# A language model's attention and feed-forward layer on one core: attends moved two slots behind the transposes of their unit

## The chip, the cores and the metric

One core of one Trainium2 chip runs the whole program. The metric is the device time of one execution in microseconds, lower is better. Engines in the text: TensorE (PE, with its weight loads PEld), VectorE (DVE), ScalarE (ACT), GpSimd (POOL) and the queue of SyncE (SP).

## What is computed

4 sequences of 1024 token ids, each id below 168, a table of 168 rows of 512, 16 heads of 32:

```python
h = softmax(table, axis=1)[x]                       # [4, 1024, 512]
a = layernorm(h)
q, k, v = (a @ W.T split in 16 heads for W in (Wq, Wk, Wv))
h = h + causal_softmax(q @ k.T / sqrt(32)) @ v @ Wp.T
h = h + layernorm(h) @ ternary(weight).T + bias     # weights rounded to -1, 0, 1 times their mean
```

All rows with the same id are equal before attention. So the kernel computes q, k and v for the 168 ids alone, and the causal softmax becomes one over ids, with the number of times that each id has been seen so far as its weight (kept as a logarithm in `lcount`).

## The kernel before

The scores of id against id, 168 x 168 for each of 16 heads, are made once and stored in DRAM (`score_rows`). Then 32 tiles of 128 tokens go through a pipeline. For a tile, POOL gathers the 128 rows of 16 x 168 scores that its ids name (`rows`, three buffers; L281). DVE adds the log counts of a head and takes the maximum (L577), ACT makes the exponentials (L394), TensorE transposes them by blocks of 128 columns into a PSUM bank of `ring` (L768, function `transpose`), ACT copies the bank to `WT` in SBUF (L387, four buffers), and TensorE multiplies it with the values in `v_blk` (L791, function `attend`) into the banks av0 (heads 0 to 8) and av1 (heads 9 to 15). The 16 x 168 columns are 21 blocks. A unit is four blocks (the sixth unit has one), so a tile is six units, and its 16 heads are dealt to them three at a time (one for the sixth).

The order is written out by slots. Every engine runs one loop over slots n; each slot takes one unit through each stage. Stages have a lag in slots: a unit's maxima and exponentials have lag 0, its transposes LT = 3 (L61), its attends LA = 4. In a slot TensorE (loop at L820) takes four steps; a step attends a block, transposes a block of a later unit and does a share of a projection. The per-tile stages stand at fixed slots counted from the tile's first one:

- O_AT: DVE divides av0 (O0, slot 9) and av1 (O1, slot 10) by the softmax sums into `o32` (L602, L605).
- OT_AT (slot 12): at the slot's end TensorE turns o32 by four transposes (L801, function `turn`) into tl0 or tl1; ACT keeps the f16 part o_hi (L409), and one slot later DVE the rest, o_lo (L612).
- H_AT: the projection with Wp, 4 matmuls in slot 14 and 8 in slot 15 (L816). N_AT (16): DVE adds the probabilities (L622); ST_AT (17): statistics (L628 to L633), POOL's bias addition and power (L321, L325); XN_AT (18): normalize (L640); XT_AT (19): turn, x_hi, and x_lo at 20 (L413, L646).
- Y_AT (22): 8 matmuls with the ternary weights; OUT_AT (23): output row (L654), stored by SP.

So by the slot's number modulo 6, with 32 tiles in flight one after the other: slot 0 has a turn of o32 and slot 1 one of xn; slot 2 has four and slot 3 eight matmuls of Wp; slot 4 has the eight of the ternary weights; slot 5 has none. An attend waits until the copy of its unit is done (L778). A transpose of a unit waits for the exponentials of the unit behind it (L762) and for its ring bank, ACT's copy for the attends of four units back (L386), the first matmul of H for o_lo.

At n == LA TensorE builds the value blocks: `place_values` (L739) multiplies identity with the values, and DVE writes `v_blk` from PSUM, which the attends wait for.

Of the kernel before, what the change touches and what calls it, by code (L numbers as in the profile page):

```python
# [24 lines left out]
def lm_tower_kernel(nc, ids, table, wq_t, wk_t, wv_t, wp_t, wf_t, bias, out, probs_dram):  # L25
# [23 lines left out]
    UNITS = -(-NB // UB)  # L49
# [8 lines left out]
    assert NB * P == H * T and all(last_head[k] - first_head[k] <= 1 for k in range(NB))  # L58


    LT, LA = 3, 4  # L61
    O_AT = (LA + UNITS - 1, LA + UNITS)
    OT_AT = O_AT[1] + 2
    OL_AT = OT_AT + 1
    H_AT = {OL_AT + 1: range(0, 4), OL_AT + 2: range(4, 12)}
    N_AT = OL_AT + 3
# [9 lines left out]
    STEPS = UB  # L76
# [9 lines left out]
    with ctx:  # L86
# [122 lines left out]
        def wait(eng, s, value):  # L209
            if value > 0:  # L210
                eng.wait_ge(s, value)

        def unit_at(n, lag):
            m = n - lag
            return divmod(m, UNITS) if 0 <= m < SLOTS else None

        def tile_at(n, at):
            t, left = divmod(n - at, UNITS)
            return t if left == 0 and 0 <= t < NT else None
# [111 lines left out]
        def _(act):  # L331
# [50 lines left out]
            for n in range(END + 1):  # L382
# [22 lines left out]

                if (t := tile_at(n, OT_AT)) is not None:
                    act.wait_ge(s_ot, t + 1)
# [8 lines left out]
        def _(dve):  # L416
# [147 lines left out]
            for n in range(END + 1):  # L564
# [32 lines left out]
                for b, (h0, h1) in enumerate(((0, HB0), (HB0, H))):  # L597
                    if (t := tile_at(n, O_AT[b])) is not None:
                        s = t % 2
# [58 lines left out]
        def _(pe):  # L658
# [80 lines left out]
            def place_values():  # L739
                pe.wait_ge(s_vt, 4)  # L740
                pe.wait_ge(s_amax, 3)
                pe.wait_ge(s_ln, 2 * TPB)
                for k in range(NB):
                    h0, h1, at = first_head[k], last_head[k], k % 8 * 2 * HD
                    if h0 // HQ == h1 // HQ:
                        spans = [(h0, h1 - h0 + 1, at)]
                    else:
                        spans = [(h0, 1, at), (h1, 1, at + HD)]
                    for h, n, to in spans:
                        mm = nc.tensor.matmul((av[0], av[1], tl[0])[k // 8][:, to:to + n * HD],  # L750
                                              v_t[:, h // HQ, turn_of[k]:turn_of[k] + P],
                                              ident[:, HD * (h % HQ):HD * (h % HQ) + n * HD], start=True, stop=True,
                                              skip_group_check=True)
                    if k % 8 == 7 or k == NB - 1:
                        mm.then_inc(s_vb_ps, 1)

            def transpose(t, u, step):
                m = t * UNITS + u
                if step >= len(blocks[u]):
                    return  # L760
                if step == 0:
                    pe.wait_ge(s_e, t * UNITS + unit_needs[u] + 1)  # L762
                    wait(pe, s_ring_out, m - NRING + 1)
                    if m < NRING:
                        pe.wait_ge(s_s_act, 2 * QUADS)
                        pe.wait_ge(s_s_dve, 2 * QUADS)
                k = blocks[u][step]
                mm = nc.tensor.transpose(ring[m % NRING][:, step * P:step * P + P], rows[:, t % NROW, k * P:k * P + P], ident[:])  # L768
                if step == len(blocks[u]) - 1:
                    mm.then_inc(s_ring_in, 1)  # L770

            def attend(t, u, step):
                m = t * UNITS + u
                if step >= len(blocks[u]):
                    return
                k = blocks[u][step]
                if step == 0:
                    pe.wait_ge(s_ring_out, m + 1)  # L778
                    if m == 0:
                        pe.wait_ge(s_vblk, 11)  # L780
                if k == 0:
                    wait(pe, s_o, 2 * t - 1)
                if k == SPLIT:
                    wait(pe, s_o, 2 * t)
                for s, h in enumerate(range(first_head[k], last_head[k] + 1)):
                    b = 0 if h < HB0 else 1
                    if s == 1 and k != SPLIT:
                        break
                    two = last_head[k] > first_head[k] and k != SPLIT
                    at = V1 * (h - HB0 * b)  # L790
                    mm = nc.tensor.matmul(  # L791
                        av[b][:, at:at + V1 * (1 + two)], WT[:, m % NWT, step, :],
                        v_blk[:, k // UB, k % UB, :, :].rearrange("p s d -> p (s d)")[:, s * V1:(s + 1 + two) * V1],
                        start=(k == 0 or (k == SPLIT and s == 1)), stop=(k == NB - 1 or (k == SPLIT and s == 0)),
                        skip_group_check=True)
                if step == len(blocks[u]) - 1:
                    mm.then_inc(s_av, 1)

            def turn(src, s):
                for c in range(KC):  # L800
                    mm = nc.tensor.transpose(tl[s][:, c * P:c * P + P], src[:, s, c * P:c * P + P], ident[:])  # L801
                return mm
# [4 lines left out]
            def project(t, passes, which, step, ready, done, made_once):  # L807
                s = t % 2
                for k, i in enumerate(which):
                    if k * STEPS // len(which) == step:  # L810
                        if i == 0:
                            pe.wait_ge(ready, t + 1)
                            if t == 0:
                                pe.wait_ge(made_once, KC)
                        c, a, b = passes[i]
                        mm = nc.tensor.matmul(tl[s][:], a[:, s, c, :], b[:, c, :], start=(i == 0), stop=(i == len(passes) - 1))  # L816
                        if i == len(passes) - 1:
                            mm.then_inc(done, 1)

            for n in range(END + 1):  # L820
                if n == LA:
                    place_values()
                    for step in range(STEPS):
                        transpose(0, 1, step)
                for step in range(STEPS):
                    if (u := unit_at(n, LA)) is not None:
                        attend(*u, step)
                    if (u := unit_at(n, LT)) is not None and n != LA:
                        transpose(*u, step)
                    for at, which in H_AT.items():  # L830
                        if (t := tile_at(n, at)) is not None:
                            project(t, wp_passes, which, step, s_olo, s_h, s_wplo)
                    for at, which in Y_AT.items():
                        if (t := tile_at(n, at)) is not None:
                            project(t, wf_passes, which, step, s_xlo, s_y, s_wtern)
                if (t := tile_at(n, OT_AT)) is not None:
                    pe.wait_ge(s_o, 2 * t + 2)
                    wait(pe, s_out, t - 1)
                    if t < 2:
                        pe.wait_ge(s_ln, 2 * TPB)  # L840
                    turn(o32, t % 2).then_inc(s_ot, 1)
                if (t := tile_at(n, XT_AT)) is not None:
                    pe.wait_ge(s_xn, t + 1)
                    turn(xn, t % 2).then_inc(s_xt, 1)
# [27 lines left out]
```

## Time and profile before

| | us |
|---|---|
| median of 3 runs (545.18 to 546.28) | 546.2 |
| the profiled execution | 546.02 |
| its span in the profile | 544.2 |
| busy: TensorE matmuls, weight loads | 461.9, 360.6 |
| busy: VectorE, ScalarE, GpSimd | 370.9, 321.5, 133.8 |
| slots of the loop that transpose | 192 |

The profile is of one execution. A row of its timeline is a start, a duration, the engine and the line, and in brackets the idle time just before it and what ended it. Matmuls are pipelined: a matmul's slice overlaps the next one's, so the distance between starts tells what one costs.

### The profile page before, as it was taken

To read this page: it belongs to the slowest core of one execution; us is meant where nothing else is said; L and a number is where in the kernel's file an instruction comes from. 1 tells how busy PE (TensorE), PEld (TensorE's weight loads), DVE (VectorE), ACT (ScalarE), POOL (GpSimd) and SP (SyncE) were. 2 spreads that over 40 slices of the span, in tenths; PEclk is the share of its full clock that TensorE was granted. 3 is DMA by queue.
4 is the path that set the end of the run, shared out by engine and by line. 5 is a ranking of instruction groups with operands and counts; after the bars stand their busy time and mean duration, and the time that the engine had idled before them with its cause. 6 is when DMAs were issued, how large, how long until landed. Compare 5 with 4: busy or idle time off the path is not lost.

```text
span 544.2 us, 10068 instructions
## 1 busy us (share of the span) xinstructions
PE 461.9 (85%) x3223; PEld 360.6 (66%) x3223; DVE 370.9 (68%) x1525; ACT 321.5 (59%) x820; POOL 133.8 (25%) x157
## 2 busy tenths in 40 slices
PE   3965988988888888888898888888888888888885
PEld 2845877767666666666676676667666667666652
DVE  5543656777777777878777777777777777777653
ACT  5462365566666666666666666666666666666620
POOL 2131100322222222222222222222222222222211
PEclk9995556799999999999999999999999999999998
DMA  8694222233334444443334443333334444441001
GB/s 293 227 306 178 64 101 103 73 114 128 133 136 141 142 141 140 141 142 123 134 127 141 141 139 127 120 119 122 126 131 142 142 140 141 142 141 40 25 34 39
DMA packets 16285, 71.28 MB, mean 131 GB/s; under 512 B 1842, under 2 KB 1874, under 8 KB 12226
## 3 DMA queue, kind: packets, MB, share of 16 engines
q0 software_dynamic: 7520, 52.43, 28.7%
q1 hardware_dynamic: 8714, 18.21, 9.9%
q8 instruction: 26, 0.43, 0.3%
q14 instruction: 25, 0.20, 0.1%
HBM read 58.29 MB, written 12.35 MB: 130 GB/s over the span
## 4 chain that ended last, share of the span: by engine, by line
issue 61%; POOL 21%; PE 13%; DVE 3%; ACT 1%; DMA 1%; POOLq 0%; SPq 0%; DVEq 0%
POOL wq L321 8%; POOL wq L286 5%; POOL rows L281 5%; PE av L791 3%; POOL rstd L325 3%; PE av L694 3%; PE ring L768 2%; PE av L750 2%; PE tl L816 1%; ACT WT L387 1%; DMA tbl<-table 1%; DVE rows L577 1%; PE tl L670 0%; PE ring L718 0%; PE tl L750 0%
## 5 line engine op out<-in xcount | busy, mean ns | idle before, releaser
L791 PEld LDWEIGHTS av<-v_blk,WT 128*128 128x128 f32 x1408 | 230.5, 204 | 122.7 <-ACT WT L387 106.0
L791 PE MATMUL av<-v_blk,WT 128*128 128x66 f32 (+1 forms) x1408 | 241.0, 267 | 54.5 <-ACT WT L387 52.4
L387 ACT COPY WT<-ring 128x512 f32<-128x512 f32 x192 | 102.3, 533 | 176.7 <-PE ring L768 175.3
L768 PE MATMUL ring<-ident,rows 128*128 128x128 f32 x672 | 197.9, 297 | 0.0
L816 PE MATMUL tl<-packed,parts 128*128 128x512 f16 x640 | 195.2, 384 | 2.3 <-DVE parts L646 1.4
L394 ACT ACTIVATE rows<-rows,nb 128x168 f32<-128x168 f32 x512 | 188.0, 430 | 11.3 <-DVE nb L577 11.3
L577 DVE CUSTOM_DVE_ANT_0 rows<-rows,lcount,neg_one 128x168 f32<-128x168 f32 x512 | 174.2, 387 | 10.7 <-DMA rows<-quad_rows,ids_col 10.7
L768 PEld LDWEIGHTS ring<-ident,rows 128*128 128x128 f32 x672 | 138.2, 206 | 10.9 <-ACT rows L394 0.3
L612 DVE TENSOR_TENSOR parts<-tl,parts 128x512 f16<-128x512 f32 x32 | 22.1, 691 | 91.3 <-ACT parts L409 91.3
L816 PEld LDWEIGHTS tl<-packed,parts 128*128 128x128 f16 x640 | 71.9, 113 | 17.6 <-issue 1.6
L321 POOL TENSOR_TENSOR wq<-wv,bias_b 128x512 f32<-128x512 f32 x32 | 42.7, 1333 | 164.5 <-DVE wv L622 154.4
L281 POOL DMA_INDIRECT rows<-score_rows,ids_col x30 | 29.2, 973 | 182.0 <-PE ring L768 181.8
L577 DVE DVE_READ_ACCUMULATOR2_ANT nb<- 128x1 f32 x512 | 42.1, 82 | 0.0
L801 PE MATMUL tl<-ident,wk 128*128 128x128 f32 x256 | 39.8, 280 | 2.6 <-DVE wk L640 1.5
L286 POOL DMA_INDIRECT wq<-probs_by_id,ids_col x32 | 32.7, 1022 | 19.3 <-DMA probs_by_id<-probs 13.4
L654 DVE SCALAR_TENSOR_TENSOR wv<-tl,thr,wq 128x512 f32<-128x512 f32 x32 | 24.0, 751 | 15.8 <-PE tl L816 15.8
L801 PEld LDWEIGHTS tl<-ident,wk 128*128 128x128 f32 x256 | 31.1, 145 | 3.7 <-DVE wk L640 2.0
L646 DVE TENSOR_TENSOR parts<-tl,parts 128x512 f16<-128x512 f32 x32 | 22.1, 690 | 13.2 <-ACT parts L413 13.2
L605 DVE TENSOR_TENSOR wk<-av,rden 128x288 f32<-128x288 f32 x64 | 27.2, 425 | 2.2
L622 DVE SCALAR_TENSOR_TENSOR wv<-tl,down,wq 128x512 f32<-128x512 f32 x32 | 23.8, 743 | 4.5 <-PE tl L816 4.5
L413 ACT CAST parts<-tl 128x512 f16<-128x512 f32 x32 | 18.3, 571 | 7.0 <-PE tl L801 7.0
L628 DVE BATCH_NORM_STATS2 st<-wv 128x6 f32<-128x512 f32 x32 | 22.0, 689 | 0.1
(109 smaller groups left out, 236.2 us busy)
## 6 DMA issues: line engine op xcount, KB each, us to landing
out<-wv SPq DMA_DIRECT2D x32, 256.0 KB, 2.2
quad_rows<-by_id SPq DMA_DIRECT2D x4, 441.0 KB
score_rows<-by_id SPq DMA_DIRECT2D x1, 1764.0 KB
wk<-wk_t SPq DMA_DIRECT2D x1, 1024.0 KB, 6.3
wq<-wq_t SPq DMA_DIRECT2D x1, 1024.0 KB, 8.5
wv<-wv_t SPq DMA_DIRECT2D x1, 1024.0 KB, 10.7
wp<-wp_t SPq DMA_DIRECT2D x1, 1024.0 KB, 12.9
wf<-wf_t SPq DMA_DIRECT2D x1, 1024.0 KB, 14.5
```

The source lines that it names most:

```text
L281: nc.gpsimd.indirect_dma_start(rows[:, t % NROW, :], None, score_rows[:, :], bass.IndirectOffsetOnAxis(ids_col[:, t:t + 1].bitcast(U32), 0 ...
L286: nc.gpsimd.indirect_dma_start(prow[:, t % 2, :], None, probs_dram[:, :], bass.IndirectOffsetOnAxis(ids_col[:, t:t + 1].bitcast(U32), 0)). ...
L321: nc.gpsimd.tensor_tensor(h2b[:, t % 2, :], h2[:, t % 2, :], bias_b[:], ALU.add).then_inc(s_h2b, 1)
L387: nc.scalar.copy(WT[:, m % NWT, 0:nblk, :], ring[m % NRING][:, 0:nblk * P].rearrange("p (a i) -> p a i", i=P)).then_inc(s_ring_out, 1)
L394: ex = nc.scalar.activation(w, w, ACT.Exp, bias=nb[:, n % 4, a:a + 1], scale=-1.0)
L577: mx = nc.vector.tensor_tensor_reduce(w, w, lcount[:, t // TPB, t % TPB, :], neg_one[:, 0:1], BIG, ALU.add, ALU.min, nb[:, n % 4, a:a + 1])
L605: nc.vector.tensor_tensor(o32[:, s, HD * h0:HD * h1].rearrange("p (h d) -> p h d", d=HD), a[:, :, 0:HD], rden[:, s, h0:h1].unsqueeze(2).to ...
L654: nc.vector.scalar_tensor_tensor(out=y[:, s, :], in0=tl[s][:], scalar=thr[:, 3:4], in1=h2b[:, s, :], op0=ALU.mult, op1=ALU.add).then_inc(s ...
L768: mm = nc.tensor.transpose(ring[m % NRING][:, step * P:step * P + P], rows[:, t % NROW, k * P:k * P + P], ident[:])
L791: mm = nc.tensor.matmul(av[b][:, at:at + V1 * (1 + two)], WT[:, m % NWT, step, :], v_blk[:, k // UB, k % UB, :, :].rearrange("p s d -> p ( ...
L801: mm = nc.tensor.transpose(tl[s][:, c * P:c * P + P], src[:, s, c * P:c * P + P], ident[:])
L816: mm = nc.tensor.matmul(tl[s][:], a[:, s, c, :], b[:, c, :], start=(i == 0), stop=(i == len(passes) - 1))
```

## The change

LA becomes 5: attends run two slots behind the transposes of their unit. The slots of O0, OT and all later stages stay; O1 moves from slot 10 to 11, one slot ahead of the turn instead of two. The transposes of unit 1, which TensorE issued behind place_values in slot 4, now stand in that slot in the usual way, ahead of it, and place_values in slot 5.

```diff
--- before.py
+++ after.py
@@ -58,9 +58,9 @@
     assert NB * P == H * T and all(last_head[k] - first_head[k] <= 1 for k in range(NB))
 
 
-    LT, LA = 3, 4
-    O_AT = (LA + UNITS - 1, LA + UNITS)
-    OT_AT = O_AT[1] + 2
+    LT, LA = 3, 5
+    O_AT = (LA + UNITS - 2, LA + UNITS)
+    OT_AT = O_AT[1] + 1
     OL_AT = OT_AT + 1
     H_AT = {OL_AT + 1: range(0, 4), OL_AT + 2: range(4, 12)}
     N_AT = OL_AT + 3
@@ -820,12 +820,10 @@
             for n in range(END + 1):
                 if n == LA:
                     place_values()
-                    for step in range(STEPS):
-                        transpose(0, 1, step)
                 for step in range(STEPS):
                     if (u := unit_at(n, LA)) is not None:
                         attend(*u, step)
-                    if (u := unit_at(n, LT)) is not None and n != LA:
+                    if (u := unit_at(n, LT)) is not None:
                         transpose(*u, step)
                     for at, which in H_AT.items():
                         if (t := tile_at(n, at)) is not None:
```

TensorE, the turn from slot 4 to slot 5 of a tile late in the program (ring0 to ring3 are the banks that transposes fill, L816 the projection, L791 the attends). Before:

```order
L816 MATMUL tl0<-packed,parts 128x512 x2
L791 MATMUL av0<-v_blk,WT 128x66
L768 MATMUL ring3<-ident,rows 128x128
L816 MATMUL tl0<-packed,parts 128x512 x2
L791 MATMUL av0<-v_blk,WT 128x33
L768 MATMUL ring0<-ident,rows 128x128
L791 MATMUL av0<-v_blk,WT 128x66
L768 MATMUL ring0<-ident,rows 128x128
L791 MATMUL av0<-v_blk,WT 128x66
```

and with the change:

```order
L816 MATMUL tl0<-packed,parts 128x512 x2
L768 MATMUL ring3<-ident,rows 128x128
L816 MATMUL tl0<-packed,parts 128x512 x2
L768 MATMUL ring3<-ident,rows 128x128
L816 MATMUL tl0<-packed,parts 128x512 x2
L791 MATMUL av0<-v_blk,WT 128x33
L768 MATMUL ring0<-ident,rows 128x128
L791 MATMUL av0<-v_blk,WT 128x66
L768 MATMUL ring0<-ident,rows 128x128
L791 MATMUL av0<-v_blk,WT 128x66
```

Before, the first attend behind the last L816 is of the unit whose transposes (ring3) stand just ahead. With the change it is of the unit in ring2, and the slot of eight L816 has one attend instead of four.

TensorE at the start, behind the last matmuls of place_values (L750). Before:

```order
L750 MATMUL tl0<-ident,v_t 128x32
L768 MATMUL ring1<-ident,rows 128x128 x4
L791 MATMUL av0<-v_blk,WT 128x33
L791 MATMUL av0<-v_blk,WT 128x66 x3
L791 MATMUL av0<-v_blk,WT 128x33
L768 MATMUL ring2<-ident,rows 128x128
L791 MATMUL av0<-v_blk,WT 128x66
```

and with the change:

```order
L750 MATMUL tl0<-ident,v_t 128x64 x3
L750 MATMUL tl0<-ident,v_t 128x32
L791 MATMUL av0<-v_blk,WT 128x33
L768 MATMUL ring2<-ident,rows 128x128
L791 MATMUL av0<-v_blk,WT 128x66
L768 MATMUL ring2<-ident,rows 128x128
L791 MATMUL av0<-v_blk,WT 128x66
```

The four transposes to ring1 have moved ahead of place_values, and the first unit's attends now have transposes of unit 2 between them.

VectorE, slots 4 and 5 (L577 maxima, L602 and L605 with 7 and 224 columns O1, L622 the stage N, L628 to L633 statistics, L654 output). Before:

```order
L577 ISA rows,nb<-rows,lcount,neg_one 128x168
L577 ISA nb 128x1
L602 RECIPROCAL rden<-av 128x7
L605 TENSOR_TENSOR wk<-av,rden 128x224
L622 SCALAR_TENSOR_TENSOR wv<-tl,down,wq 128x512
L577 ISA rows,nb<-rows,lcount,neg_one 128x168
L577 ISA nb 128x1
L628 BN_STATS st<-wv 128x6
L630 BN_AGGR mv<-st 128x2
L633 TENSOR_SCALAR vs<-mv 128x1
```

and with the change:

```order
L577 ISA rows,nb<-rows,lcount,neg_one 128x168
L577 ISA nb 128x1
L622 SCALAR_TENSOR_TENSOR wv<-tl,down,wq 128x512
L577 ISA rows,nb<-rows,lcount,neg_one 128x168
L577 ISA nb 128x1
L602 RECIPROCAL rden<-av 128x7
L605 TENSOR_TENSOR wk<-av,rden 128x224
L628 BN_STATS st<-wv 128x6
L630 BN_AGGR mv<-st 128x2
L633 TENSOR_SCALAR vs<-mv 128x1
```

O1 has moved from ahead of L622 to between the single maximum of slot 5 and the statistics.

## Rows read from the trace of the kernel before

**Rows 1.** The page: engines' busy time, and the clock in 40 slices.
```profile
PE 461.9 (85%) x3223; PEld 360.6 (66%) x3223; DVE 370.9 (68%) x1525; ACT 321.5 (59%) x820; POOL 133.8 (25%) x157
...
PEclk9995556799999999999999999999999999999998
```

**Rows 2.** Waits: us in total, times, longest; the last row of 59 to 92 us alone.
```profile
PEld av L791 <- ACT WT L387: 106.0, 158, 1.1
...
PE av L791 <- ACT WT L387: 52.4, 149, 0.7
...
PEld av L791 <- ACT WT L387: 7.1, 8, 1.1
```

**Rows 3.** Stretches: busy us (instructions) by engine, PEclk, DMA share, GB/s.
```profile
300.95:315.31 14.36, 12.72 (x93) 9.85 (x94) 10.29 (x45) 9.27 (x25) 3.83 (x4) 1.00 0.40 133
...
89.96:522.50 432.54, 382.78 (x2784) 297.56 (x2783) 314.90 (x1309) 275.48 (x711) 112.79 (x117) 0.99 0.37 126
```

**Rows 4.** Timeline, all engines, end of a slot 5 (start us, us, engine, line).
```profile
313.79 0.28 PE L768 MATMUL ring<-ident,rows 128*128 128x128 f32 x1
...
314.36 0.28 PE L768 MATMUL ring<-ident,rows 128*128 128x128 f32 x1
...
314.67 0.59 ACT L387 COPY WT<-ring 128x512 f32<-128x512 f32 x1 [0.52 <-PE ring L768]
...
315.31 0.41 PE L791 MATMUL av<-v_blk,WT 128*128 128x33 f32 x2 [0.68 <-ACT WT L387]
...
315.56 0.31 PE L768 MATMUL ring<-ident,rows 128*128 128x128 f32 x1
```

**Rows 5.** Timeline of PE in the same tile: split block, projections.
```profile
301.80 0.28 PE L768 MATMUL ring<-ident,rows 128*128 128x128 f32 x1
...
302.28 0.31 PE L768 MATMUL ring<-ident,rows 128*128 128x128 f32 x1
...
306.50 0.38 PE L816 MATMUL tl<-packed,parts 128*128 128x512 f16 x1
...
306.89 0.38 PE L816 MATMUL tl<-packed,parts 128*128 128x512 f16 x1
...
307.24 0.31 PE L768 MATMUL ring<-ident,rows 128*128 128x128 f32 x1
...
307.82 0.27 PE L768 MATMUL ring<-ident,rows 128*128 128x128 f32 x1
...
308.36 0.27 PE L768 MATMUL ring<-ident,rows 128*128 128x128 f32 x1
```

**Rows 6.** Timeline of PE at half clock: last T, turn, next first T.
```profile
82.27 0.45 PE L768 MATMUL ring<-ident,rows 128*128 128x128 f32 x1
...
83.84 0.46 PE L768 MATMUL ring<-ident,rows 128*128 128x128 f32 x1
```

**Rows 7.** Timeline of ACT and DVE in that tile, slot 0 to 1.
```profile
302.62 0.58 ACT L387 COPY WT<-ring 128x512 f32<-128x512 f32 x1 [1.39 <-PE ring L768]
303.10 1.08 ACT L394 ACTIVATE rows<-rows,nb 128x168 f32<-128x168 f32 x3
...
304.09 0.57 ACT L409 CAST parts<-tl 128x512 f16<-128x512 f32 x1
...
304.69 0.69 DVE L612 TENSOR_TENSOR parts<-tl,parts 128x512 f16<-128x512 f32 x1 [2.94 <-ACT parts L409]
```

**Rows 8.** Timeline of DVE: O1 and the row behind it, slot 4.
```profile
309.88 0.20 DVE L602 RECIPROCAL rden<-av 128x7 f32<-128x7 f32 x1
...
310.43 0.74 DVE L622 SCALAR_TENSOR_TENSOR wv<-tl,down,wq 128x512 f32<-128x512 f32 x1
```

**Rows 9.** Timeline of PE at the start, behind place_values.
```profile
56.74 1.09 PE L768 MATMUL ring<-ident,rows 128*128 128x128 f32 x4
57.67 2.31 PE L791 MATMUL av<-v_blk,WT 128*128 128x33 f32 x10
```

**Rows 10.** Stretch in which the clock fell, columns as in rows 3.
```profile
97.00:98.00 1.00, 0.98 (x5) 0.99 (x6) 0.96 (x2) 0.30 (x1) 0.00 (x0) 0.53 0.00 0
```

## The prediction

> **How I name things.** A slot's number is meant modulo 6, "slot 0" to "slot 5". T is one transpose of a block, A one attend, O0 and O1 the two evacuations of the attends, H and Y one wide matmul of the two projections, turn the four transposes at the end of slots 0 and 1. This kernel's measurement can tell some 0.2% (1 us) from no change.
>
> **What bounds the kernel now.** I read the page first. TensorE's matmuls are busy for 85% of the span, its weight loads for 66%, and its clock is at half in slices 4 to 6 and full or nearly so from slice 9 on [rows 1]. Then the waits: of all that TensorE waits for, one thing is large, the attends' weight loads waiting for ScalarE's copy WT<-ring, 106.0 us in 158 times; the same wait counted on the matmuls is 52.4 us [rows 2]. The stretches give the rhythm: one tile of six slots takes 14.36 us at full clock, in which DVE works 10.29 us and ScalarE 9.27 us; and 30 tiles take 432.54 us [rows 3]. The timeline at the end of slot 5 shows the wait itself: last T at 314.36, the copy at 314.67, the next slot's first A at 315.31, only 0.05 us after the copy's end, its first T at 315.56 [rows 4]. So the loop that sets the pace is TensorE's work of a slot, then a copy of about 0.6 us under which nothing of TensorE is left to do, six times in a tile, less where projections cover it.
>
> **What the slot is worth without the wait.** Prices are starts against starts, inside slots, where nothing waits. T+A: two steps from 313.79 to 314.36, 0.285 each [rows 4]. Among the projections [rows 5]: H to H across one A 0.39; T to T across two H 0.54. With the three I solve: H 0.215, T 0.11, A 0.175. The first A of a unit has 33 columns: H, A, T takes 0.35, so it costs 0.135. The block that is split into two calls takes 0.48 from T to T, 0.195 more than a plain one. From T across a turn and a first A to the next T takes 1.57 at half clock [rows 6], 0.785 at full, so a turn costs 0.54. A tile has 21 T (2.31), 15 plain A (2.63), six first ones (0.81), the split (0.20), 20 H and Y (4.30) and two turns (1.08): **11.32 us** of TensorE's work that nobody interrupts. The other 3.04 of the 14.36 are the wait; the weight loads' 106.0 us over 32 tiles are 3.3, which agrees.
>
> Here the choice of the row decides. Counted on the matmuls the wait is 52.4 us, 1.6 a tile, since a matmul's slice covers the draining of what is in the array. The Trainium skill (Perfetto Trace Analysis, section Identifying the Most-Contended Engine) says that busy time of matmuls misleads, because pipelined instructions look smaller in the trace, and that the weight loads' busy share tells the headroom. By the matmul rows the sum would end about 52 us below the kernel before, by the weight loads about 106 below. My step prices use neither and side with the second.
>
> **The change, part by part.**
> 1. *Attends one slot later.* In slot n TensorE attends unit n-5 while it transposes unit n-3. The copy of n-5 was released at the end of slot n-2, so a whole slot (the shortest is 1.1 us) covers its 0.6 us. All 3.04 us a tile go. The buffers allow it: the copy into WT waits for the attend of four units back, which lies two slots behind it, and a transpose for the copy of four units back. Nothing is added but one slot at the end.
> 2. *What is late next.* I follow two chains from the last T of a slot. (a) The first T of a slot waits for the exponentials that ScalarE makes two slots earlier, behind that slot's copy: last T to copy 0.34, copy to exponentials 0.48 [rows 7], three of them 1.08, and some 0.1 to the T: 2.0. TensorE's own work from the last T of slot 4 to the first T of slot 0 is 0.11+0.43+0.135, three steps of 0.285, and 0.11+0.135: 1.78. It waits **0.22** in slot 0. In other slots there is more work between. (b) H of slot 2 waits for DVE's o_lo, behind ScalarE's o_hi, behind slot 0's exponentials: 0.34, 0.48, 0.99 to o_hi, 0.60 to o_lo, its 0.69 and 0.05 [rows 7]: 3.15. TensorE needs 0.785, then 1.05 (three steps and the split), 0.785 and 0.11: 2.73. It waits **0.42** in slot 2. Together 0.64: the new period is **12.0 us**, 2.36 less. Bounds for what comes after: none of it (11.32, if the starts overlap better) and twice it with a little more (12.8). I take 12.0, because each link has its own row.
> 3. *O1 a slot later on DVE*, now behind N and ahead of the statistics of slot 5. It costs DVE 0.55 [rows 8], as before; DVE's 10.29 still fit 12.0 and it has 2.94 us of idle ahead of o_lo in each tile [rows 7], so this is hidden in the steady part: 0. Were that idle gone, it would be 0.55 a tile at most. The turn of slot 0 follows O1 by more than a slot's work. O0 keeps its slot and its distance to its attends.
> 4. *Start.* Unit 1's four transposes, 1.09 us, go ahead of place_values and push it and DVE's value blocks back by 1.4 (with 0.3 for their own exponentials). Behind it they are gone, and so is the slot of attends with no transposes between (2.31 us for ten records, [rows 9]; eight of them are that slot's); the first T of slot 5 comes about 0.5 earlier. Up to the clock's rise the old wait takes 7.1 us in 8 times [rows 2], at half clock. I give back 0.6 for chain (a), as ScalarE also prepares weights there. Net gain 7.0.
> 5. *End.* H of the last tile but one now shares its slot with four attends instead of one: three A, 0.53. In the tail nothing hides O1 in front of the statistics and the output that the last turn waits for: 0.55. Loss 1.1.
> 6. *Queues.* ScalarE's, POOL's and SP's lists of work are the same; the gathers of rows are asked for by the transposes, whose slot stays, and are due nine slots later. They come as much sooner as the tile is shorter: 0.
>
> **The sum.** The profiled execution took 546.02 us, span 544.2, and the median of the three runs is 546.2, so the two agree. 544.2 - 7.0 - 30 x 2.36 (70.8) + 1.1 = 467.5; with the 1.8 outside the span 469.3, and I add 0.7 for tiles in which DVE also mends the logarithms. **470 us.**
>
> **The rivals.**
> - *The next chain takes more.* ScalarE's order (copy, exponentials, o_hi) or DVE's is longer than its links, and 0.8 us more a tile is lost: 12.8, 30 x 0.8 = 24 more, **494 us**. The matmul rows' reading gives the same end (546 less 52). For it: two chains already lie 0.22 and 0.42 beyond TensorE's work, and margins of other chains are some tenths. Against: both engines have over 1.7 us of free time a tile.
> - *More comes back.* The chains fit and the period is 11.32: 20 less, and the clock rises some us sooner: **448 us**. Against: the chains' links are measured.
> - *Slower: the clock.* Between the last Y of slot 4 and the first H of slot 2 TensorE does only A, T and turns. In the kernel before the clock once fell to 0.53 in such a stretch, at 97 us [rows 10]. If it fell so in every tile, the 4.6 us of that stretch would take 9.2, the chains' 0.64 would be hidden, and the period would be 15.9: +1.56 x 30 = 47, so **588 us**. It decides from 3.0 us of such work (14.36 less 11.32) at half clock per tile. Against: over 30 tiles the mean is 0.99 with the waits in place, and the tile shown has 1.00 [rows 3]; without waits the stretch is shorter and denser. The Trainium skill (TensorE: Matmul & The Clock Gate, section PE-mode transpose) says that transposes do not count as TensorE being busy and do not bring the full clock; by it a stretch of transposes is in danger at any density. The steady tiles, where transposes and turns are 2.4 of those 4.6 us, do not bear it out, the one fall at 97 us might.
> - *The wait only moves*: the attends wait for something of ScalarE's all the same, and the time is **546 us**. The order shows no such thing: the copy is two slots back.
>
> **How the numbers follow.** Forecast 0.66, more lost to the next chain 0.18, more comes back 0.12, the clock 0.03, no change 0.01. The likeliest is 470. The range reaches to the values of the two neighbours, 448 to 495, and so holds the forecast (0.66) and about half of each neighbour (0.15): 0.81. Faster by over 0.2%: 0.96; within: 0.01; slower: 0.03.
>
> **What would show it.** In the profile after, the wait of the weight loads of av for WT falls from 106 us to a few; the period of a tile, first A of slot 3 to the same, is 12.0; ring's weight loads in slot 0 wait 0.2 to 0.3 for the exponentials and tl's in slot 2 0.4 for o_lo; DVE's idle ahead of o_lo shrinks from 2.9 to under 1.5; the first H comes 7 us sooner. I am wrong if a new wait of 1 us or more stands in each tile, if the clock is under 0.95 after 120 us, or if the period is over 12.8.

## The result and the profile after

The changed kernel takes **470.1 us**, median of four runs (469.36 to 472.11), against 546.24 us (545.18 to 546.31) of the kernel before on the same chip: a ratio of 0.862 [0.859, 0.864]. Its profiled execution has a span of 467.6 us, so 76.6 less than the 544.2 before. Times are compared between fast runs, and one execution of a later version (ScalarE's o_hi first), 769.6 us where its other three took 456 to 458, is left out of its ratio with its cause unknown. The page, engines and clock:

```profile
PE 423.9 (91%) x3223; PEld 358.7 (77%) x3223; DVE 373.9 (80%) x1525; ACT 318.4 (68%) x820; POOL 136.1 (29%) x157
...
PEclk9997558979999999999999999999999999999998
```

The work of the weight loads is the same (358.7 us, 360.6 before, [rows 1]); the span around it is shorter. The half clock of the start has shrunk from three slices to two. A second, shorter fall, which was in slice 8 before (0.7, [rows 1]), now stands in slice 9. The waits of the whole span, largest of TensorE and what feeds it:

```profile
DVE parts L612 <- ACT parts L409: 33.4, 31, 2.0
...
PEld tl L816 <- DVE parts L612: 18.4, 31, 2.0
...
PE tl L816 <- DVE parts L612: 12.5, 31, 1.8
PEld ring L768 <- ACT rows L394: 11.0, 6, 9.2
```

The attends' wait for the copy, 106.0 us in 158 times [rows 2], is no longer in the list. In its place H waits for o_lo, 31 times and some 0.5 us each; nearly all of the last row, 9.2 us of 11.0, is one wait at the start. The stretches (busy us and instructions by engine, PEclk, DMA share, GB/s) of the start, of 30 tiles, of the last 15 of them, and of one tile:

```profile
90.00:98.00 8.00, 5.97 (x27) 4.65 (x28) 7.89 (x32) 2.81 (x8) 2.19 (x2) 0.61 0.60 203
73.00:74.00 1.00, 1.00 (x8) 1.00 (x7) 1.00 (x6) 0.27 (x1) 0.00 (x0) 0.50 0.00 0
74.00:75.00 1.00, 1.00 (x8) 1.00 (x7) 0.26 (x2) 0.88 (x3) 0.00 (x0) 0.62 0.00 0
78.32:445.24 366.92, 352.00 (x2784) 299.74 (x2783) 320.78 (x1325) 273.65 (x714) 114.94 (x117) 0.99 0.43 149
265.41:445.24 179.83, 175.12 (x1397) 149.32 (x1396) 153.68 (x644) 135.96 (x354) 55.63 (x57) 1.00 0.42 145
256.25:268.27 12.02, 11.69 (x94) 9.95 (x93) 10.39 (x45) 9.19 (x25) 3.90 (x4) 1.00 0.45 157
```

The steady period is 179.83 / 15 = 11.99 us, where 12.0 was forecast and 14.36 stood before [rows 3]; the tile shown takes 12.02, and only the last of the 15 is shorter. Over all 30 tiles the mean is 12.23, because the first of them run through the 90 to 98 us stretch, where PE has gaps and the clock is half again. The timeline of one tile from the end of slot 4 to the first H of slot 2 holds both chains:

```profile
258.36 0.59 ACT L387 COPY WT<-ring 128x512 f32<-128x512 f32 x1 [0.77 <-PE ring L768]
...
258.59 0.31 PE L791 MATMUL av<-v_blk,WT 128*128 128x33 f32 x2
...
259.62 0.28 PE L768 MATMUL ring<-ident,rows 128*128 128x128 f32 x1
...
259.98 0.33 PE L768 MATMUL ring<-ident,rows 128*128 128x128 f32 x1
...
261.21 0.59 ACT L387 COPY WT<-ring 128x512 f32<-128x512 f32 x1 [0.35 <-PE ring L768]
...
261.69 1.09 ACT L394 ACTIVATE rows<-rows,nb 128x168 f32<-128x168 f32 x3
...
262.68 0.57 ACT L409 CAST parts<-tl 128x512 f16<-128x512 f32 x1
...
263.28 0.69 DVE L612 TENSOR_TENSOR parts<-tl,parts 128x512 f16<-128x512 f32 x1 [1.17 <-ACT parts L409]
...
263.39 0.31 PE L768 MATMUL ring<-ident,rows 128*128 128x128 f32 x1
...
264.03 0.39 PE L816 MATMUL tl<-packed,parts 128*128 128x512 f16 x1 [0.34 <-DVE parts L612]
```

The copy of 258.36 now runs with an attend starting in the middle of it, at 258.59. From the last T of slot 5 (259.62) to the first T of slot 0 (259.98) are 0.36 us where 0.245 (a T and a first A) is TensorE's own: chain (a) costs 0.12. From the last T of slot 1 (263.39) to H (264.03) are 0.64 us where H elsewhere follows T after 0.11 (T at 258.05, H at 258.16): chain (b) costs 0.53. The rows of chain (b) from the copy to H are the ones predicted: 0.48 to the exponentials, 0.99 to o_hi, 0.60 to o_lo, 0.75 to H. They add up to 3.14 with the 0.32 in front, 3.15 by forecast; what came out shorter is TensorE's own way, 2.61 us (T at 260.89 to T at 263.39, and 0.11) where 2.73 was forecast.

The start, first the maximum of unit 0 and then PE's first H of the program:

```profile
43.09 0.40 DVE L577 CUSTOM_DVE_ANT_0 rows<-rows,lcount,neg_one 128x168 f32<-128x168 f32 x1 [9.64 <-DMA rows<-quad_rows,ids_col]
```

```profile
76.94 0.39 PE L816 MATMUL tl<-packed,parts 128*128 128x512 f16 x1 [0.38 <-DVE parts L612]
```

and then a stretch of the timeline in which TensorE waits as nowhere later:

```profile
87.24 1.36 POOL L321 TENSOR_TENSOR wq<-wv,bias_b 128x512 f32<-128x512 f32 x1 [9.46 <-issue]
87.52 1.63 DVE L561 SCALAR_TENSOR_TENSOR packed<-wf,thr,packed 128x512 f16<-128x512 f32 x1
88.57 1.04 POOL L325 TENSOR_TENSOR rstd<-vs,neg_half 128x1 f32<-128x1 f32 x1
89.64 0.55 DVE L640 TENSOR_SCALAR wk<-wv,mv,rstd 128x512 f32<-128x512 f32 x1 [0.49 <-POOL rstd L325]
...
90.24 0.65 PE L801 MATMUL tl<-ident,wk 128*128 128x128 f32 x4 [3.12 <-DVE wk L640]
...
92.23 0.68 DVE L612 TENSOR_TENSOR parts<-tl,parts 128x512 f16<-128x512 f32 x1
...
92.97 0.61 PE L816 MATMUL tl<-packed,parts 128*128 128x512 f16 x1 [1.79 <-DVE parts L612]
```

This is the first tile's XN: POOL's bias addition starts 4.2 us after N has ended (83.02), the inverse deviation and XN follow late, and the turn and the next H wait 3.12 and 1.79 us, while DVE also prepares ternary weights (L559, L561) in those slots.

### The profile page after: what moved, and what is told of

Read it like the earlier page. It is cut to its first block, busy times and chain, and to the rows that moved or that the text cites. A ratio compares the mean times of both kernels' runs of the same rounds, so it can differ in the third digit from the quotient of the medians.

```text
span 467.6 us, 10068 instructions
## 1 busy us (share of the span) xinstructions
PE 423.9 (91%) x3223; PEld 358.7 (77%) x3223; DVE 373.9 (80%) x1525; ACT 318.4 (68%) x820; POOL 136.1 (29%) x157
## 4 chain that ended last, share of the span: by engine, by line
PE 68%; ACT 11%; DVE 8%; issue 6%; DMA 4%; POOL 1%; POOLq 0%; ACTq 0%; SPq 0%; DVEq 0%
PE tl L816 29%; PE av L791 18%; PE ring L768 14%; ACT rows L394 7%; DVE parts L612 4%; ACT parts L409 3%; DMA rows<-quad_rows,ids_col 2%; PE av L694 2%; PE av L750 2%; DMA quad_rows<-by_id 1%; DVE rows L577 1%; DMA tbl<-table 1%; ACT WT L387 1%; POOL wq L321 1%; PE ring L718 0%
## 5 line engine op out<-in xcount | busy, mean ns | idle before, releaser
L791 PEld LDWEIGHTS av<-v_blk,WT 128*128 128x128 f32 x1408 | 236.2, 202 | 26.8 <-issue 1.4
L791 PE MATMUL av<-v_blk,WT 128*128 128x66 f32 (+1 forms) x1408 | 220.4, 252 | 0.7 <-DVE v_blk L538 0.7
L816 PE MATMUL tl<-packed,parts 128*128 128x512 f16 x640 | 196.9, 385 | 13.9 <-DVE parts L612 12.5
L577 DVE CUSTOM_DVE_ANT_0 rows<-rows,lcount,neg_one 128x168 f32<-128x168 f32 x512 | 175.4, 388 | 9.7 <-DMA rows<-quad_rows,ids_col 9.6
L387 ACT COPY WT<-ring 128x512 f32<-128x512 f32 x192 | 102.8, 535 | 91.8 <-PE ring L768 91.6
L768 PEld LDWEIGHTS ring<-ident,rows 128*128 128x128 f32 x672 | 133.0, 199 | 22.8 <-ACT rows L394 11.0
L816 PEld LDWEIGHTS tl<-packed,parts 128*128 128x128 f16 x640 | 70.9, 112 | 33.9 <-DVE parts L612 18.4
L577 DVE DVE_READ_ACCUMULATOR2_ANT nb<- 128x1 f32 x512 | 41.1, 80 | 0.0
L286 POOL DMA_INDIRECT wq<-probs_by_id,ids_col x32 | 33.9, 1060 | 20.3 <-DMA probs_by_id<-probs 14.4
L622 DVE SCALAR_TENSOR_TENSOR wv<-tl,down,wq 128x512 f32<-128x512 f32 x32 | 24.0, 750 | 7.5 <-PE tl L816 6.2
L605 DVE TENSOR_TENSOR wk<-av,rden 128x288 f32<-128x288 f32 x64 | 27.2, 424 | 2.2
L654 DVE SCALAR_TENSOR_TENSOR wv<-tl,thr,wq 128x512 f32<-128x512 f32 x32 | 24.0, 751 | 3.5 <-PE tl L816 3.3
L413 ACT CAST parts<-tl 128x512 f16<-128x512 f32 x32 | 18.6, 580 | 7.0 <-PE tl L801 7.0
L409 ACT CAST parts<-tl 128x512 f16<-128x512 f32 x32 | 18.3, 571 | 7.0 <-PE tl L801 7.0
```

Of the source, the lines that this page charges most:

```text
L286: nc.gpsimd.indirect_dma_start(prow[:, t % 2, :], None, probs_dram[:, :], bass.IndirectOffsetOnAxis(ids_col[:, t:t + 1].bitcast(U32), 0)). ...
L387: nc.scalar.copy(WT[:, m % NWT, 0:nblk, :], ring[m % NRING][:, 0:nblk * P].rearrange("p (a i) -> p a i", i=P)).then_inc(s_ring_out, 1)
L409: nc.scalar.copy(o_hi[:, t % 2], tl[t % 2][:].rearrange("p (c i) -> p c i", c=KC)).then_inc(s_ohi, 1)
L577: mx = nc.vector.tensor_tensor_reduce(w, w, lcount[:, t // TPB, t % TPB, :], neg_one[:, 0:1], BIG, ALU.add, ALU.min, nb[:, n % 4, a:a + 1])
L791: mm = nc.tensor.matmul(av[b][:, at:at + V1 * (1 + two)], WT[:, m % NWT, step, :], v_blk[:, k // UB, k % UB, :, :].rearrange("p s d -> p ( ...
```

## The experiments

Theory at the outset: the gain is the attends' wait and nothing else, and behind it stands chain (b). Rivals: O1's new place has a part in it; the order of TensorE's work, not the wait, makes the gain; TensorE's own work is the next bound.

**The changed kernel again**, with no edit.

> The changed kernel itself, as the measure for its neighbours on the same chip: 470 us, ratio 0.861.

469.67 us, ratio 0.865 [0.860, 0.869]; its trace has the same 3.12 and 1.79 us of waits, ended at 90.34 and 93.07. The bubble at 90 us belongs to the kernel.

**Lag one, O1 a slot later.** The kernel before with the other half of the change:

```diff
-    O_AT = (LA + UNITS - 1, LA + UNITS)
-    OT_AT = O_AT[1] + 2
+    O_AT = (LA + UNITS - 1, LA + UNITS + 1)
+    OT_AT = O_AT[1] + 1
```

> Only the evacuation is moved: attends one slot behind as before, O1 in slot 11 instead of 10. My theory (O1's move costs nothing in the steady part, 0.55 us in the tail): 546 to 547 us, ratio 1.000 to 1.002, and the weight loads still wait some 106 us for the copy. Rival (part of the gain or of the loss comes from the evacuation's place): over 548 or under 544.

546.48 us, ratio 1.002 [1.000, 1.005]. **Lag two, O1 where it was**, the complement:

```diff
-    O_AT = (LA + UNITS - 2, LA + UNITS)
-    OT_AT = O_AT[1] + 1
+    O_AT = (LA + UNITS - 2, LA + UNITS - 1)
+    OT_AT = O_AT[1] + 2
```

> Only the attends are moved: lag two, O1 kept in slot 10, two slots ahead of the turn, where it waits for the attend in the same slot of TensorE. My theory: as the changed kernel or up to 1 us better, since O1 no longer stands in the tail's chain: 469 to 471 us. Rival (the change needs the later O1, since VectorE would wait for the attend with the maxima of the next slot behind it): 475 us or more.

471.6 us, ratio 0.865 [0.861, 0.870], 0.6 us above what the theory allowed and well under the rival's 475. So the lag carries the gain and O1's place nothing that could be measured.

**Lag two with the old wait.** The order of the changed kernel, but each attend waits for the copy of the unit after its own, which is the one just issued, as with a lag of one:

```diff
-                        pe.wait_ge(s_ring_out, m + 1)
+                        pe.wait_ge(s_ring_out, min(m + 2, SLOTS))
```

> The changed kernel's order, but each attend waits for the copy of one unit later, so the old wait stands at the old place again (no arithmetic differs). My theory (the wait is the whole gain): back to 545 to 550 us, the weight loads of av waiting 100 us or more for the copy. Rival (the gain lies in the other pairing of attends, transposes and projections, or in the start): clearly under 535 us.

545.4 us, ratio 1.000 [0.998, 1.003]. Its wait has come back in full:

```profile
PEld av L791 <- ACT WT L387: 105.3, 157, 1.2
```

This is the cleanest of the tests: same instructions, same order, one number in one wait, and all of the gain is gone.

**ScalarE's o_hi ahead of the exponentials** of its slot, in the changed kernel. This takes 1.0 us out of chain (b) and puts it on nothing that TensorE needs soon:

```diff
+                if (t := tile_at(n, OT_AT)) is not None:
+                    act.wait_ge(s_ot, t + 1)
+                    wait(act, s_h, t - 1)
+                    nc.scalar.copy(o_hi[:, t % 2], tl[t % 2][:].rearrange("p (c i) -> p c i", c=KC)).then_inc(s_ohi, 1)
                 if (u := unit_at(n, 0)) is not None:
...
-                if (t := tile_at(n, OT_AT)) is not None:
-                    act.wait_ge(s_ot, t + 1)
-                    wait(act, s_h, t - 1)
-                    nc.scalar.copy(o_hi[:, t % 2], tl[t % 2][:].rearrange("p (c i) -> p c i", c=KC)).then_inc(s_ohi, 1)
```

> The changed kernel with ScalarE's o_hi ahead of that slot's exponentials instead of behind them. My theory: the first matmul of H no longer waits for o_lo (0.50 us a tile between the last ring start and it), the period falls from 12.0 to about 11.5, 454 to 458 us. Rival (o_lo's chain is not what sets the pace, VectorE or the exponentials are, which now come 0.6 us later): 468 us or more, the wait standing at the ring's weight loads for the exponentials.

457.62 us, ratio 0.839 [0.837, 0.841]. From 200 to 400 us (columns as above):

```profile
200.00:400.00 200.00, 200.00 (x1619) 173.23 (x1619) 177.24 (x766) 160.47 (x422) 67.89 (x69) 1.00 0.49 165
```

PE is busy for all of it and no row of its waits is left in the stretch. From the first A of one slot 5 to that of the next are 11.51 us (300.46 to 311.97); the step prices had given 11.32 for TensorE's own work. A little of chain (a) is still in it: T follows the first A of slot 0 after 0.25 us, where elsewhere it is 0.14 (300.46 to 300.60).

```profile
301.60 0.31 PE L792 MATMUL av<-v_blk,WT 128*128 128x33 f32 x2
301.85 0.33 PE L769 MATMUL ring<-ident,rows 128*128 128x128 f32 x1
```

So chain (b) was what stood between, and with it gone TensorE's own work, 11.40 us, is the bound but for 0.11.

**The ternary weights four slots earlier** (`TERN_AT` 16 to 12), for the bubble at 90 us.

> The changed kernel with VectorE's preparation of the ternary weights in slots 12 to 15 instead of 16 to 19. Theory: TensorE's two waits of 3.1 and 1.8 us at 87 to 93 us go and the clock does not fall behind them; 462 to 466 us. Rival (the work only delays o_lo and the first H in its new place): 469 us or more.

467.03 us, ratio 0.857 [0.856, 0.859], beside 0.862 and 0.865 of the two runs of the changed kernel: 2 to 4 us, less than the theory asked (462 to 466) and more than the rival (469 or more). The two waits of the bubble are gone, but DVE now has that work ahead of the first o_lo, and H waits there:

```profile
80.46 0.61 PE L816 MATMUL tl<-packed,parts 128*128 128x512 f16 x1 [1.80 <-DVE parts L612]
```

**Both**, o_hi first and the ternary weights earlier.

> o_hi first and the ternary weights early together. If both theories hold and their gains are separate: 447 to 453 us. If VectorE's 10.3 us a tile become the next bound: 455 us or more.

454.1 us, ratio 0.833 [0.829, 0.837], a little above the 447 to 453 that was expected. A wait of the turn stays:

```profile
89.62 1.25 POOL L321 TENSOR_TENSOR wq<-wv,bias_b 128x512 f32<-128x512 f32 x1 [9.56 <-issue]
...
91.47 0.55 DVE L641 TENSOR_SCALAR wk<-wv,mv,rstd 128x512 f32<-128x512 f32 x1 [2.62 <-POOL rstd L325]
...
92.07 1.11 PE L802 MATMUL tl<-ident,wk 128*128 128x128 f32 x4 [2.44 <-DVE wk L641]
```

N had ended at 85.98, so POOL is 3.6 us late by itself, with no wait to show for it. It is the first plain operation of POOL behind its partition reductions. **Both, and POOL touched**: one tiny power behind the second partition reduction, where POOL has nothing to do.

```diff
             nc.gpsimd.partition_all_reduce(wsum[:], wabs[:], P, RADD).then_inc(s_wsum, 1)
+            pool.wait_ge(s_warm, 1)
+            nc.gpsimd.tensor_tensor(warm[:], warm[:], neg_half[:], ALU.pow).then_inc(s_warm, 1)
```

> o_hi first and ternary weights early, plus one tiny power on POOL right behind its second partition reduction. In all runs so far POOL's first bias addition starts 3.6 to 5.4 us after the data it needs, with nothing that the profile shows ahead of it, and TensorE's turn of xn waits for it (2.4 us at 92 us, then a fall of the clock). Theory (POOL pays once to come back to such an operation after a partition reduction, and an earlier tiny one pays it where nobody waits): 447 to 452 us, the first bias addition within 0.2 us of its data. Rival (the delay is tied to the place or to that form of operation): 453 us or more, the delay unchanged.

**449.67 us**, ratio 0.823 [0.818, 0.828], as the theory had it: the best version of this study, some 4% under the changed kernel. POOL's timeline:

```profile
65.55 0.39 POOL L311 PARTITION_ALL_REDUCE wsum<-wabs  x1
72.87 0.73 POOL L313 TENSOR_TENSOR warm<-warm,neg_half 128x2 f32<-128x2 f32 x1 [6.93 <-issue]
...
87.48 1.35 POOL L323 TENSOR_TENSOR wq<-wv,bias_b 128x512 f32<-128x512 f32 x1 [7.29 <-DVE wv L625]
```

The 6.9 us are paid in the tiny operation, and the bias addition starts 0.08 us behind its data (N ends at 87.40). **POOL touched, alone**, on the changed kernel:

> The changed kernel with that tiny power alone. VectorE is late by its own weights' preparation there too (its normalization waited 0.5 us for POOL), so little is left to win: theory 468 to 471 us, TensorE's wait of 3.1 us shrinking by 0.5; rival (POOL's late start is what holds the turn): 465 us or less.

468.98 us, ratio 0.858 [0.854, 0.863]; the turn's wait fell from 3.12 to 1.70 us, where a fall of 0.5 was expected, and the time hardly, as was expected. So POOL's late start holds the turn for a part of the wait only.

**A lag of three.** If the wait is gone at two, a third slot should be free:

```diff
-    LT, LA = 3, 5
-    O_AT = (LA + UNITS - 2, LA + UNITS)
+    LT, LA = 3, 6
+    O_AT = (LA + UNITS - 2, LA + UNITS - 1)
```

> Attends three slots behind instead of two (O0 and O1 in slots 10 and 11). My theory (a lag of two hides the copy whole; what is left is two chains that start at the last transpose of a slot and do not pass through the attends): no gain in the steady part, 470 to 473 us, the later place_values and the longer tail cost 1 to 2 us. Rival (the copy or its semaphore still costs a little at lag two): 462 to 467 us.

512.48 us, ratio 0.942 [0.939, 0.944]. Neither the theory nor the rival allowed for 42 us more. Its waits, and DVE in a tile of 13.28 us:

```profile
DVE rden L602 <- PE av L791: 55.5, 31, 1.9
```

```profile
306.08 0.20 DVE L602 RECIPROCAL rden<-av 128x7 f32<-128x7 f32 x1 [1.94 <-PE av L791]
```

O1 now stands in the slot right behind its attends, with no slot between, and DVE, in order, waits 1.9 us in front of it with the rest of its slot queued behind. That looked like the cause. **A lag of three with O1 and all later stages a slot later** (`LT, LA = 3, 6` and nothing else):

> Lag three again, but with O1 in slot 12, the turn in slot 13 and all later stages a slot later, so that O1 follows its last attend by a slot as in the changed kernel. Lag three with O1 in slot 11 measured 512 us; VectorE's reciprocal there waited for the attends in 31 tiles, 55.5 us. Theory (that wait, not the lag, cost the 42 us): it goes, and the time is 473 to 490 us; not 470, as the turns and H now stand beside other transposes and chain (b) has some 0.5 us less cover. Rival (lag three is dear in itself, by the value buffers or the banks): over 505 us.

509.25 us, ratio 0.933 [0.928, 0.938]: the 55.5 us are gone, and only 3 us with them (5 by the ratios), so that wait alone was not it; the rival's bound of 505 held. One tile (columns as above), and DVE and POOL in it:

```profile
299.89:312.93 13.04, 11.86 (x94) 9.98 (x93) 11.32 (x45) 9.26 (x25) 4.00 (x5) 1.00 0.42 146
```

```profile
310.79 0.75 DVE L622 SCALAR_TENSOR_TENSOR wv<-tl,down,wq 128x512 f32<-128x512 f32 x1 [1.36 <-PE tl L816]
...
311.77 1.39 DVE L577 CUSTOM_DVE_ANT_0 rows<-rows,lcount,neg_one 128x168 f32<-128x168 f32 x1
```

```profile
311.63 1.34 POOL L321 TENSOR_TENSOR wq<-wv,bias_b 128x512 f32<-128x512 f32 x1 [6.41 <-DVE wv L622]
```

DVE is busy 11.32 us with the 45 operations that took 10.39, and the difference is one maximum in each tile of 1.39 us in place of 0.39, while POOL adds the bias. In the changed kernel the one maximum of slot 5 starts 0.17 us ahead of POOL's addition (257.12 and 257.29) and takes its usual 0.38; behind it stand O1 and the statistics, so no maximum starts under the addition. To see whether this is the cost of the lag, **half of the addition**: the same with POOL adding 256 of the 512 columns; the other half of the sum is left out.

> Lag three with O1 a slot later (509 us), where one maximum in each tile took 1.39 us instead of 0.39 while POOL's bias addition (1.34 us) ran, and VectorE lies on the chain into the turn. Here POOL adds the bias to 256 of the 512 columns only; the other half of that sum is left out. Theory (the maximum is held by POOL's addition, and that with VectorE's place on the chain makes lag three dear): the long maximum falls to 0.7 to 0.8 us, and the time by 0.6 x 31 = 19 us, to 487 to 495 us. Rival (the long maximum has another cause, or VectorE is not on the chain): 504 us or more.

501.55 us, ratio 0.921 [0.917, 0.926]. DVE and POOL:

```profile
305.14 0.80 POOL L321 TENSOR_TENSOR wq<-wv,bias_b 128x256 f32<-128x256 f32 x1 [6.46 <-DVE wv L622]
...
305.28 0.85 DVE L577 CUSTOM_DVE_ANT_0 rows<-rows,lcount,neg_one 128x168 f32<-128x168 f32 x1
```

The long maximum followed the addition, from 1.39 to 0.85 us, and the kernel gained 7.7 us (6 by the ratios), where the theory had 14 to 22 and the rival at most 5: between the two. The steady tiles agree with the theory. From one bias addition to the next are 13.04 us with the whole addition, 12.55 with half of it and 12.02 in the changed kernel, so 0.49 us a tile came back for the 0.54 that the maximum lost. The trace of lag three with the whole addition shows by which way a late VectorE reaches TensorE, which waits at two places of the tile (the first row is of the turn of o32, whose buffer is also called wk in the rows, the second of the first H):

```profile
301.94 0.75 DVE L654 SCALAR_TENSOR_TENSOR wv<-tl,thr,wq 128x512 f32<-128x512 f32 x1
```

```profile
302.84 0.63 PE L801 MATMUL tl<-ident,wk 128*128 128x128 f32 x4 [0.50 <-DVE wv L654]
...
306.00 0.39 PE L816 MATMUL tl<-packed,parts 128*128 128x512 f16 x1 [0.68 <-DVE parts L612]
```

The turn writes the bank that the output (L654) reads, and comes 0.78 us behind the last T (302.06) instead of 0.11; H comes 0.98 behind its T instead of 0.11. These 1.54 us on top of TensorE's own 11.40 are the 13.04 to within 0.1. From the start of N to the end of the output DVE needs 4.94 us, 3.31 in the changed kernel: the hold of 1.00 is in it, and 0.63 for two more maxima, since O1, the statistics and the output now stand behind three maxima in slot 0 and no longer behind the single one of slot 5. From the output the way goes on over the turn, o_hi, o_lo and H to the next N, and that closes a ring round the tile. Lag three with the earlier O1 has no held maximum, but O1's wait of 1.94 us stands in the same place, and DVE needs 5.34 us from N to the output (303.07 to 308.41). With half of the addition the turn comes only 0.24 us behind T, and H still 1.03.

So in steady tiles the collision is about 0.9 of the 1.02 us that lag three costs (an estimate: 0.49 for 0.54, taken up to the full 1.00). The rest of the some 40 us lies outside them: while DVE also mends the logarithms, two tiles take 27.2 us in this trace (24.05 with a lag of two, 26.1 in its own steady part) and up to 27.8 with half of the addition, and the first tiles are longer too. Why the mending costs that much there was not tested, and no run has a lag of three with neither the collision nor O1's wait; that part **stays open**.

## Why the prediction came out

*What bounds the kernel.* Held. The wait of the weight loads was the one to follow: 76 us came back, more than the 52.4 of the matmul rows could give [rows 2], and the two runs that restore or keep the wait stand at 1.000 and 1.002. It is also some 30 less than the 106.0 of the row. Here the Trainium skill (Perfetto Trace Analysis, section Identifying the Most-Contended Engine), which calls matmul busy time misleading, and the trace agree. Of the 106, 31 x 0.65 = 20 went to the two chains behind it, and 4.9 to the bubble at 90 us; the some 5 us that are left over were not followed.

*TensorE's own work, 11.32 us.* With chain (b) out of the way the period is 11.51, of which 0.11 is chain (a): 11.40, so 0.08 too small.

*The steady period, 12.0 us.* It measured 11.99, 12.02 in a tile by itself. Its parts were 0.22 and 0.42 by forecast and 0.12 and 0.53 in the trace: two small misses of opposite sign, so the second decimal is luck. The second came from the turn, priced by halving a distance at half clock (1.57 to 0.785); at full clock it measured 0.70 and 0.72 (260.89 to 261.59, 262.67 to 263.39), so TensorE reached H sooner and waited longer. Moving o_hi, which touches (b), took 0.51 us off the period and 12.5 us off the time. The links of a chain had been read with the old wait in place and kept their lengths without it.

*The start, 7.0 us: mis-sized.* The first A of slot 15 came 11.64 us sooner (89.96, now 78.32), the first H 10.3. Some 2.1 us are no work of the change: the gathered rows landed at 43.09 us instead of 45.18, and in the profiles of the other versions anywhere from 43.2 to 45.9. Counted from that maximum to the first H, the kernel before takes 42.1 us, the changed one 33.9 in each of three profiles of lag two (33.85, 33.87, 33.85): 8.25, and to slot 15 9.55. The rest of the miss, 2.55 us to slot 15, fits the clock, though no run held it back. It rose at about 74.8 us, in attends, transposes and turns that follow one another without a gap, and before any H; in the kernel before it rose at 90, inside H. The 3.56 us from there to slot 15 would be up to twice as long at half clock. The prediction's sum had the old wait at half clock but let the clock rise in the same work as before.

*Thirty tiles, 70.8 us: mis-sized the other way.* They gave 432.54 - 366.92 = 65.6. The first tiles hold the bubble at 90 to 93 us, 4.9 us of waits. The clock is back at half from about 91.8 to 98.6, but that is no new loss, as before the change it was at half for as long (97.1 to 103.9). Point 6 had put POOL's queue at zero because its list of work is the same. Its list is, but its first addition is late by itself, and it was so before the change too, by 5.4 us (N ends at 93.39):

```profile
92.64 0.75 DVE L622 SCALAR_TENSOR_TENSOR wv<-tl,down,wq 128x512 f32<-128x512 f32 x1 [1.14 <-PE tl L816]
...
98.81 1.26 POOL L321 TENSOR_TENSOR wq<-wv,bias_b 128x512 f32<-128x512 f32 x1 [10.11 <-issue]
...
102.93 1.06 PE L801 MATMUL tl<-ident,wk 128*128 128x128 f32 x4
```

There DVE waited 2.55 us for POOL ahead of XN, and the turn came late enough, 9.5 us behind N, to hide all of it. Point 4 took ScalarE's weight preparation into account and forgot DVE's.

*The tail, 1.1 us.* 22.36 against 21.7 before: 0.66.

The sum of the trace is 544.2 - 11.64 - 65.62 + 0.66 = 467.6. The forecast of 470 thus met 470.1 with help: its start was 4.6 us too small and its tiles 5.2 too large, and these two missed terms nearly cancel. What holds by itself is the period, to about 0.1 us in each of its parts.

*The rivals.* No more was lost to the next chain, as long as the lag is two; at three, where that rival was not put, something of its kind happened, 13.0 us a tile. More coming back (448) did not happen but was to be had: it is what o_hi first, the ternary weights and POOL touched give, 449.7. The slower clock did not come. From 120 to 440 us the granted clock is 1.00, though each tile has over 5 us of attends, transposes and turns alone (258.6 to 264.0 in the one shown). The Trainium skill (TensorE: Matmul & The Clock Gate, section PE-mode transpose) has transposes not counted as busy; here the clock rose and stayed up in stretches where transposes stand between attends, so at that density the trace doesn't bear out a fall. In the first tiles it did fall, at 97 us before and at 91.8 after, each time behind waits of TensorE. A stretch of transposes alone was not tried.

## What to carry to other kernels

Where an engine's work depends on another's answer of 0.6 us to what it has just issued, put one more independent unit of work between them, and here no more than that: the second slot gave 14% and the third took 7 to 8 points back, as it shifted which work met in a slot, in the steady tiles a maximum with POOL's addition above all. Before trusting a period, walk each chain from its own rows and price the second one, since it takes the place of the first; here moving one ScalarE cast ahead of three exponentials was worth another 2.3 points. A forecast of the steady part doesn't hold for the first tiles, where preparation work, first uses of an engine and the clock have to be followed by themselves.

## What the runs showed of the hardware

**The first plain operation of POOL behind its partition reductions** started 6.93 us after the engine was free (6.83 in the other run), with nothing to wait for. The same power had run earlier in the program (L268), so it is not its first use. Once this was paid, the addition followed its data in 0.08 us. Unpaid, the first bias addition came 4.2, 1.3 and 3.6 us behind the end of N (83.02, 88.72 and 85.98 us, in the changed kernel, with the ternary weights earlier, and with both), but 9.46, 10.10 and 9.56 behind POOL's last indirect transfer, which is the steadier number; so the delay seems to begin before the data is there. What starts it was not isolated, nor why the indirect transfers in between don't pay it. The Trainium skill (GPSIMD Engine Reference, section Instruction dispatch) puts a load of code at approximately 6 us for the first call into a freshly loaded kernel, with no instruction in the profile; here nothing shows in the profile either, and the delay is some 0.9 us longer. That it is such a load is not shown.

**A DVE operation with two operands in SBUF that starts while POOL adds two operands of SBUF is held.** The maximum takes 0.39 us alone, 1.39 when it starts 0.14 behind an addition of 1.34, and 0.85 behind one of 0.80; the ternary step 0.75 and 1.63. It ends 0.2 us (the ternary step 0.55) behind POOL each time. Started 0.17 ahead of the addition it keeps its 0.38, and the addition its 1.34. Two operands are not the only such form: with POOL touched alone, a comparison of one f32 operand (the first of the two ternary steps) took 1.49 us in place of 0.48, started 0.14 behind the addition. The Trainium skill (SBUF — State Buffer, section Who interferes with whom) says that a VectorE instruction with two SBUF inputs contends with a GpSimd instruction that reads SBUF, and that issue order decides which of the two blocks. The trace agrees: it was the later one that was held.

**The clock** rose from 1.2 to 2.4 GHz in a stretch in which TensorE did only attends, transposes and turns (0.50 in 73 to 74 us, 0.62 in 74 to 75), and went back to half from about 91.8 to 98.6, behind the 3.12 us wait, with H among the work. In the kernel before it was at half from 97.1 to 103.9, behind waits for the copy (0.68 each), and rose in a turn and the attends that follow it.
